# Convolution sums of a graph network handed over in groups of four units instead of one by one

## The diff under test

The four PSUM banks of the sums now hold four units each, side by side, so that sixteen units fit. TensorE waits for rows, one-hots and PSUM once per four units, with the counts of the last of the four, and signals once behind the fourth; VectorE waits for the sums once per four units. The counters still count units.

```diff
--- before.py
+++ after.py
@@ -1649,7 +1649,7 @@
     unit_end, unit_table = lists[0:2]
     src_cols, dlu_cols = lists[-2:]
     R = 4
-    AHEAD = 4
+    GROUP = 4
     LEAD = 4
     SLOTS = NB * PB
     COUNTS = (1 << 15) - 1
@@ -1670,6 +1670,10 @@
         sum_done, add_done = sem(f"{name}_sum_done"), sem(f"{name}_add_done")
         s_idx, s_lists, s_dlu, s_ends, s_free, s_dve = (sem(f"{name}_{x}") for x in ("idx_in", "lists", "dlu_in", "ends_in", "free_ready", "dve"))
         half = UITERS // 2
+
+        def part(n):
+            at = n % GROUP * width
+            return sums[:, n // GROUP % R, at:at + width]
 
         def loop(eng, body):
 
@@ -1761,10 +1765,11 @@
                         columns(m + 1, 1 - u)
                     for b in range(UL):
                         n = m * UL + b
-                        dve.wait_ge(sum_done, n + 1 + 2 * UL)
-                        dve.wait_ge(add_done, n + R)
+                        if b % GROUP == 0:
+                            dve.wait_ge(sum_done, n + GROUP + USED)
+                        dve.wait_ge(add_done, n + R * GROUP)
                         t = flat[:, bass.ds(tiles[b] * width, width)]
-                        nc.vector.tensor_tensor(t, t, sums[:, b % R, 0:width], ALU.add).then_inc(add_done, 1)
+                        nc.vector.tensor_tensor(t, t, part(n), ALU.add).then_inc(add_done, 1)
                         if more and b % 2:
                             onehots(1 - u, b - 1)
                         if fc and b == 2:
@@ -1773,7 +1778,7 @@
                         fc.finish(dve, m, u, i)
 
                 make_frees(nc, dve, Link(dve, s_dve), free_f, free_row, s_ends, s_free)
-                dve.sem_inc(add_done, R)
+                dve.sem_inc(add_done, R * GROUP)
                 dve.wait_ge(s_lists, 32)
                 dve.wait_ge(s_dlu, 16)
                 if fc:
@@ -1796,13 +1801,15 @@
                     needs = regs[UL:2 * UL]
                     for b in range(UL):
                         n = m * UL + b
-                        pe.wait_ge(rows_ready, needs[b] & COUNTS)
-                        pe.wait_ge(onehot_done, n + 1)
-                        pe.wait_ge(add_done, n + 1 + R - AHEAD)
+                        if b % GROUP == 0:
+                            pe.wait_ge(rows_ready, needs[b + GROUP - 1] & COUNTS)
+                            pe.wait_ge(onehot_done, n + GROUP)
+                            pe.wait_ge(add_done, n + GROUP)
                         for j in range(2):
-                            last = nc.tensor.matmul(sums[:, b % R, 0:width], S[:, u * CH + 2 * b + j, :],
+                            last = nc.tensor.matmul(part(n), S[:, u * CH + 2 * b + j, :],
                                                     flat[:, bass.ds(slots[b] * (2 * width) + j * width, width)], start=j == 0, stop=j == 1)
-                        last.then_inc(sum_done, 1)
+                        if b % GROUP == GROUP - 1:
+                            last.then_inc(sum_done, GROUP)
                         if fc and b == 0:
                             fc.turn(pe, m, u)
                         if fc and 4 <= b < 7:
```

## The computation

```python
def gcn_conv(x, src, dst, W, b, n):
    h = x @ W
    loop = jnp.arange(n, dtype=src.dtype)
    s = jnp.concatenate([src, loop])
    d = jnp.concatenate([dst, loop])
    deg = jax.ops.segment_sum(jnp.ones(s.shape, h.dtype), d, num_segments=n)
    dinv = jnp.where(deg > 0, jax.lax.rsqrt(jnp.maximum(deg, 1.0)), 0.0)
    norm = dinv[s] * dinv[d]
    msg = h[s] * norm[:, None]
    out = jax.ops.segment_sum(msg, d, num_segments=n)
    return out + b
...
x = gcn_conv(x, src, dst, W1, b1, n)
x = jax.nn.relu(batch_norm(x, g1, be1))
feats.append(x)
x = gcn_conv(x, src, dst, W2, b2, n)
x = jax.nn.relu(batch_norm(x, g2, be2))
feats.append(x)
cat = jnp.concatenate(feats, axis=1)
return jax.nn.relu(cat @ Wfc + bfc)
```

## Where the time went without the edit

| | |
|---|---|
| Median of 3 runs | 6795.43 us (6793.78 to 6813.44) |
| The profiled execution | 6790.95 us, span 6789.1 us |
| TensorE matmul busy | 4711.9 us (69%) |
| VectorE busy | 3620.5 us (53%) |
| GpSimd busy | 4805.7 us (71%) |
| Gathers of the two convolutions | 3128, first start 2696.0 us, last 6696.1 us |
| Granted TensorE clock from 2700 to 4600 us | 0.50 |

### Profiler output for the unedited kernel

How to read it: one execution, slowest core, us unless ns; L and a number is a source line. 1 busy time by engine, 2 the same in 40 slices (tenths; PEclk the granted TensorE clock), 3 DMA queues, 4 the chain that set the end, 5 groups by cost and what they waited for, 6 DMA issues and landing times. The chain is left out here.

```text
span 6789.1 us, 113289 instructions
## 1 busy us (share of the span) xinstructions
PE 4711.9 (69%) x27189; PEld 3567.9 (53%) x27409; DVE 3620.5 (53%) x10995; ACT 2121.4 (31%) x6088; POOL 4805.7 (71%) x4797
## 2 busy tenths in 40 slices
PE   2699999999999985555555555556666666666655
PEld 2466666666666664444444444445555545554543
DVE  5588888888888887333333333333333333333324
ACT  3577777777777776000000000002000000000001
POOL 2777777777777755777777777773777777777775
PEclk7899999999999998555555555555555555555556
DMA  5777777777777756222222222222111111111115
GB/s 181 248 211 223 216 217 215 219 218 218 215 222 217 219 166 206 53 53 53 53 53 53 53 53 53 53 53 60 34 34 34 35 35 34 35 34 34 33 27 165
DMA packets 518284, 778.47 MB, mean 115 GB/s; under 512 B 144324, under 2 KB 394972, under 8 KB 517481
## 3 DMA queue, kind: packets, MB, share of 16 engines
q0 software_dynamic: 176288, 376.45, 21.4%
q1 hardware_dynamic: 303586, 359.85, 16.5%
q10 hardware_dynamic: 37783, 34.96, 1.6%
HBM read 693.70 MB, written 81.14 MB: 114 GB/s over the span
## 5 line engine op out<-in xcount | busy, mean ns | idle before, releaser
L1724 POOL DMA_INDIRECT c_g<-conv_table,c_idx x3128 | 2959.1, 946 | 1073.7 <-issue 951.8
L1803 PE MATMUL c_sums<-c_g,acc 128*128 x7040 | 1974.1, 441 | 1666.0 <-SPq L1687 1567.2
L1803 PEld LDWEIGHTS c_sums<-c_g,acc 128*128 128x128 f32 x7040 | 1628.2, 323 | 2165.5 <-issue 2154.2
L1036 POOL DMA_INDIRECT acc<-gat_table,ga_idx x1564 | 1587.6, 1015 | 613.4 <-issue 452.4
L1767 DVE TENSOR_TENSOR acc<-acc,c_sums 128x128 f32 (+1 forms) x1760 | 447.3, 254 | 2645.6 <-PE c_sums L1803 2433.9
L1415 PE MATMUL ga_sums<-ga_wg,ga_S 128*128 128x265 f32 x3520 | 910.5, 401 | 10.0 <-DVE ga_wg L1288 9.9
L1752 DVE TENSOR_SCALAR acc<-iota_row,c_dcol 128x128 f32<-128x128 f32 x3520 | 806.4, 323 | 1.4 <-issue 0.5
L1365 PE MATMUL ga_dstp<-ga_oht,ga_h 128*128 128x256 bf16 x5280 | 725.5, 274 | 74.3 <-DMA ga_att<-attr_rows 47.4
L1415 PEld LDWEIGHTS ga_sums<-ga_wg,ga_S 128*128 128x128 f32 x3520 | 635.1, 190 | 175.6 <-issue 55.6
L1221 DVE SCALAR_TENSOR_TENSOR ga_prod<-acc,ga_a_dst,ga_dstp 128x512 f32<-128x512 f32 x880 | 622.7, 737 | 85.2 <-ACT acc L1073 79.6
L1908 ACT COPY acc<-t_tp 128x512 f32<-128x512 f32 (+1 forms) x25 | 14.4, 577 | 1986.1 <-PE t_tp L1926 1986.0
(11 more groups left out here) (247 smaller groups left out, 3648.0 us busy)
## 6 DMA issues: line engine op xcount, KB each, us to landing
ga_h<-h_parts SPq DMA_DIRECT2D x880, 192.0 KB
ga_dl<-dl_rows SPq DMA_DIRECT2D x110, 512.0 KB
c_g<-conv_table,c_idx POOLq DMA_INDIRECT x3128, 2.5
acc<-gat_table,ga_idx POOLq DMA_INDIRECT x1564
h_parts<-h_split SPq DMA_DIRECT2D x14, 1344.0 KB
gat_table<-h_out SPq DMA_DIRECT2D x14, 952.0 KB
x_rows<-md_x SPq DMA_DIRECT2D x14, 896.0 KB
fc_x<-x_rows ACTq DMA_DIRECT2D x98, 128.0 KB
```

Of the source, the lines that this page charges most:

```text
L1036: pool.indirect_dma_start(G[:, (v * PC + j) * HROW:(v * PC + j + 1) * HROW], None, gat_table, bass.IndirectOffsetOnAxis(idx[:, c:c + 1], 0 ...
L1724: pool.indirect_dma_start(G[:, c % (2 * SLOTS), :], None, table, bass.IndirectOffsetOnAxis(idx[:, c:c + 1], 0)).then_inc(rows_in[c // 2 % ...
L1803: last = nc.tensor.matmul(sums[:, b % R, 0:width], S[:, u * CH + 2 * b + j, :], flat[:, bass.ds(slots[b] * (2 * width) + j * width, width) ...
```

## On the chip

New time over old: 1.0022, so close to no change.

The changed kernel took 6815.12 us (median of 38 runs, 6796.33 to 6828.41), the kernel before 6797.99 us in the runs beside it (39 runs, 6782.95 to 6815.21). The ratio is 1.0022 with an interval of 1.0017 to 1.0028: slower by about 15 us of 6798 (the two medians alone differ by 17 us). That is within 0.3%, and clear of the scatter.

The account below looks back on a forecast made before the run. The prediction took GpSimd's successive gathers to bound both convolutions. It added about 3 us for each convolution's last group to 6795.4 us, giving 6801 us, range 6789 to 6816; same 0.91.

Parts of the forecast that it names:

- The loss that it reckoned, 6 us: At the ends of the two convolutions: about 3 us more, twice, added to 6795.4 us.
- GpSimd's gathers bound the convolutions: Both convolutions: GpSimd writes one indirect gather after another, 1564 x 1.249 = 1953 us per convolution.
- waits taken away from TensorE and VectorE win nothing: Three of four waits and signals removed are off GpSimd's path; TensorE already idles for landed rows; faster 0.03.
- the ring of 40 gathers takes the longer hold: GpSimd's gather ring: 40 gathers, 50 us, exceed the 12 us added before slots are freed, so GpSimd should not wait.
- a loss of 0.25 us in each group: Way to a slower end: late release empties the ring; over 440 groups 110 us, giving 6911 us; slower 0.06.
- The last group of each convolution: Behind each convolution's last rows: four units instead of two, last add at 4659.4 instead of 4656.56, about 3 us more.
- a gather takes 1.249 us whatever the engines behind it do: GpSimd in both convolutions: 0.944 us per gather plus 0.305 us until the next, unaffected by the engines behind.

## Afterwards

### Why the prediction was right, and what it left out

The forecast was no change: 6801 us where 6815.12 was measured, within the range of 6789 to 6816 by 0.9 us. The loss that it reckoned, 6 us, was less than half of the 15 us, and it was added to a median of three runs that lay 2.6 us below the later median of 39. That the change is small follows from what the prediction reasoned; that the time still lies in the range is in part luck, since a term as large as the reckoned one was left out.

- That GpSimd's gathers bound the convolutions, and that waits taken away from TensorE and VectorE win nothing: right. TensorE's idle time that ends with an announcement grew from 1567.2 to 2094.5 us, and nothing of the time was won.
- That the ring of 40 gathers takes the longer hold: right. GpSimd waited for a slot once, for 0.3 us, before and after; a loss of 0.25 us in each group, by which a late release would have emptied the ring, did not appear.
- The last group of each convolution, reckoned at about 3 us each because four units and not two then stand behind the last rows: right. From the last gather's start to the last add it was 6.14 and is 9.58 us, and 5.94 and 9.18 us in the second convolution, 6.7 us in all. With the last iteration handed over unit by unit again, and nothing else changed back, the tails were 6.27 and 5.98 us.
- That a gather takes 1.249 us whatever the engines behind it do: this step failed. It was read from a minimum and a median 2 ns apart, and the loss sits in neither. The gathers' busy time rose by 7.9 us, from 2959.1 to 2967.0, because those above 955 ns went from 42 to 210 of 3128. Most of them are the ones in which one of VectorE's one-hots starts 60 to 140 ns behind the gather's own start, directly behind another one-hot: 178 such meetings after the change and 25 before, and every one of these gathers was long, against 0 of 33 and 0 of 31 where that one-hot was the first of its run. With the one-hots' input row moved from SBUF to PSUM and the groups kept, 30 gathers were long, against 252 on the same chip with the input in SBUF and the last iteration unit by unit; without one-hots there were 32.

The main cause of the measured 15 us is thus both together, about half each: a longer tail (from the last gather's start to the last add) at two places, 6.7 us, and one-hots that now start just behind the start of more gathers, 7.9 us. With the last iteration handed over unit by unit and the one-hots' input in PSUM, and the groups kept elsewhere, the kernel took 0.9998 of the time before (0.9988 to 1.0007); with the first of these edits alone it took 1.0012 of it, with the second alone 1.0013.

For why an input in PSUM helps, the Trainium skill has a reason. Its page "VectorE: DVE Perf Modes", section "Why PSUM operands drop a tier", says that a PSUM operand keeps VectorE out of the modes that use two SBUF ports, and its page "SBUF — State Buffer", section "Who interferes with whom", that tensor_scalar can enter these modes and that whichever of VectorE and GpSimd issues first then keeps the other out until its instruction is over. The traces agree in three things: the one-hots slowed from 293 to 341 ns, the gathers no longer suffered, and with the input in SBUF each engine delays the other (a gather grew from 945 to 1077 ns at the most, one-hots from 280 to 467 ns on the mean where they started 500 to 600 ns behind a gather's start), while with the input in PSUM neither does. They also show what this reason does not cover: the first one-hot of a run never lengthened a gather that it met at 60 to 140 ns (0 of 33). That a port is what is contended for was not measured by itself here, nor was the slower pace of the one-hots tried without PSUM.

Why the harmful meetings were fewer before is counted in the traces: in the first convolution 340 of 437 runs of four one-hots began 400 to 600 ns behind a gather's start and were through before the next one, while in the changed kernel 372 of 437 began 800 ns or more behind and reached into the next gather. What stays open is which part of the longer hand-over (sixteen matmuls, adds in a row) sets that new distance. On the chip where these two edits were measured the lengthened gathers cost more, 12.5 us, than the 7.9 us of the first pair of traces; that too is open.

### What to carry to other kernels

Fewer waits on engines that wait for another one anyway won nothing here, and whatever is handed over in larger groups is paid once at the end of each stage: reckon the last group from the last input to the last output. Where one engine bounds a stage with thousands of equal instructions, 2.5 ns on their mean is 8 us; look at the mean and the number of long ones, since the median hides it, and ask what the other engines do in the same moments. Where VectorE compares beside GpSimd's gathers, an input in PSUM can take the harm away, if a bank is free and VectorE has time to spare (341 instead of 293 ns for each comparison here).

### What the runs showed of the hardware

A gather is lengthened by a one-hot from SBUF to SBUF that starts about 50 to 170 ns behind the gather's own start, if another one-hot stands directly before it (196 ns earlier): 178 of 178 were longer than 955 ns at 60 to 140 ns, and the longest took 1077 ns instead of 945. A first one-hot of a run does nothing there (0 of 33). Of 482 gathers with a one-hot at 160 to 240 ns 10 were long, most of them at the near edge. An estimate from these edges: it is as if the gather, some 170 ns behind its start, waited until some 125 ns of the one-hot were over.

The middle gather took 944 or 945 ns in four traces and 947 ns in the four of the chip on which the PSUM input was tried with the groups: about 9 us in this kernel, as large as the effect under study. It goes with the chip and not with the kernel, as far as eight traces show: the gathers of the attention layer, which is the same in all of them, have a median of 949 ns in the same four traces and 947 ns in the others.

TensorE's granted clock rose with the groups, though the matmuls are the same. The views of one stretch in each convolution, first of the kernel before, then of the changed one (stretch, its length, busy us of TensorE's matmuls, its weight loads, VectorE, ScalarE and GpSimd, granted clock, DMA share, GB/s):

```profile
2700.00:4640.00 1940.00, 1024.67 (x3488) 801.53 (x3488) 635.22 (x2741) 0.00 (x0) 1467.63 (x1552) 0.50 0.20 53
4750.00:6690.00 1940.00, 1232.41 (x4278) 958.40 (x4277) 621.62 (x2929) 104.81 (x192) 1467.45 (x1552) 0.51 0.16 33
```

```profile
2700.00:4640.00 1940.00, 810.10 (x3488) 751.83 (x3488) 609.61 (x2722) 0.00 (x0) 1467.88 (x1551) 0.60 0.20 53
4750.00:6690.00 1940.00, 1020.00 (x4262) 936.68 (x4263) 593.07 (x2913) 104.87 (x192) 1468.78 (x1548) 0.57 0.16 33
```

At 0.50 TensorE stayed at the lower of its two levels, 1.2 GHz, through nearly all of the first convolution (3.4 us were at the higher one), working in short pieces of four or eight matmuls; with sixteen in a row and longer pauses the mean was 0.60, and 386 of the 1940 us were at 2.4 GHz. Its matmuls took 810.1 us instead of 1024.7, and none of it reached the end.
